# An attention loop in a fused kernel: two heads scored together, transposes and values staged later

### Which function is being tuned?

```python
    def _L0_xattn_ref(x, latents, ln_m_g, ln_m_b, ln_l_g, ln_l_b, Wq, Wkv, Wout):
        ...
        x = layer_norm(x, ln_m_g, ln_m_b)
        lat = layer_norm(latents, ln_l_g, ln_l_b)
        q = lat @ Wq
        kv_input = jnp.concatenate([x, lat], axis=1)
        kv = kv_input @ Wkv
        k, v = jnp.split(kv, 2, axis=-1)
        ...
        dots = jnp.einsum('bhid,bhjd->bhij', q, k) * scale
        attn = jax.nn.softmax(dots, axis=-1)
        out = jnp.einsum('bhij,bhjd->bhid', attn, v)
        ...
        return out @ Wout

    def _L0_ffn_ref(x, gate_w, w1, w3, w2):
        probs = jax.nn.softmax(jnp.einsum('btd,de->bte', x, gate_w), axis=-1)
        expert_weights, expert_indices = jax.lax.top_k(probs, TOP_K)
        expert_weights = expert_weights / expert_weights.sum(-1, keepdims=True)
        for i in range(E):
            wi = jnp.where(expert_indices == i, expert_weights, 0.0).sum(-1)
            h = jax.nn.silu(jnp.einsum('btd,df->btf', x, w1[i])) * jnp.einsum('btd,df->btf', x, w3[i])
            out = out + jnp.einsum('btf,fd->btd', h, w2[i]) * wi[..., None]
        return out
    x = x + _L0_xattn_ref(ctx_1024, _layernorm(x), ...)
    x = x + _L0_ffn_ref(_layernorm(x), ...)
```

### What does the change do?

Scores of two heads are issued alternately into two banks, with one maximum for both; the exponentials stay one by one. The probabilities are divided for both heads in one instruction, transposed six at a time, and copied by VectorE instead of ScalarE. The values follow two steps behind the scores, and the output projection of a batch is done for all eight pairs at once, in two lumps (`o`) in the second step of the next batch. The probabilities have two buffers, and the heads' outputs are kept for all pairs.

```diff
-        probs = sb("probs", [P, TPP, KC * P], fp32, attn)
+        probs = sb("probs", [P, 2, TPP, KC * P], fp32, attn)
...
-        oT = sb("oT", [P, 2, NQ], fp32r, attn)
+        oT = sb("oT", [P, PAIRS, 2, NQ], fp32r, attn)
...
-        PROJ, SCORE, TRANS, ACC, HEADS = banks[0:2], banks[2:4], banks[4:6], banks[6], banks[7]
+        psum = stack.enter_context(nc.psum_tensor("psum", [P, 8, 512], fp32))
+        banks = [psum[:, n, :] for n in range(8)]
+        SCORE = [psum[:, 2 * c:2 * c + 2, 0:NKV] for c in range(QC)]
+        TRANS = psum[:, 4:6, :].rearrange("p a n -> p (a n)")[:, 0:2 * KC * P]
+        PROJ = banks[6:8]
...
-        ITEMS = [[(1, "q"), (3, "k")] for _ in range(PAIRS)]
-        ITEMS[0] = [(0, ("v", 0, 1)), (1, "q"), (3, "k"), (3, ("v", 0, 2))]
+        ITEMS = [[(0, "av"), (1, "k"), (2, "q")] for _ in range(PAIRS)]
+        ITEMS[0] += [(3, ("v", 0, 1)), (3, ("v", 0, 2))]
+        ITEMS[1] += [(3, ("o", c)) for c in range(QC)]
         for c in range(KC):
-            ITEMS[1 + c] += [(3, ("v", 1, c))]
-        ITEMS[6] += [(3 + d, ("x", 0, d)) for d in range(DC)]
-        ITEMS[7] = [(1, "q"), (3, "k"), (3, ("v", 0, 0))]
+            ITEMS[2 + c] += [(3, ("v", 1, c))]
+        ITEMS[6] += [(3, ("x", 0, d)) for d in range(DC)]
+        ITEMS[7] = [(0, "av"), (2, "k"), (2, "q"), (3, ("v", 0, 0))]
...
-                    for j in range(TPP):
-                        pool.wait_ge(rinv_done, 2 * s + j // 2 + 1)
-                        nc.gpsimd.tensor_tensor(probs[:, j, 0:NKV], probs[:, j, 0:NKV],
-                                                rinv[:, q % 2, j:j + 1].broadcast_to([P, NKV]),
+                    for c in range(QC):
+                        pool.wait_ge(rinv_done, QC * s + c + 1)
+                        both_heads = probs[:, q % 2, 2 * c:2 * c + 2, 0:NKV]
+                        nc.gpsimd.tensor_tensor(both_heads, both_heads,
+                                                rinv[:, q % 2, 2 * c:2 * c + 2].unsqueeze(2).broadcast_to([P, 2, NKV]),
                                                 ALU.mult).then_inc(probs_ready, 1)
...
+            def exponentials(s, c, par):
+                act.wait_ge(max_done, QC * s + c + 1)
+                wait(act, trans_done, QC * (s - 2) + c + 1)
+                for h in range(2):
+                    j = 2 * c + h
+                    nc.scalar.activation(probs[:, par, j, 0:NKV], SCORE[c][:, h, :], ACT.Exp,
+                                         bias=negmax[:, par, j:j + 1],
+                                         accum_out=rowsum[:, par, j:j + 1]).then_inc(exp_done, 1)
...
+            def maxima(s, c, par):
+                dve.wait_ge(scores_done, 2 * (QC * s + c + 1))
+                nc.vector.tensor_reduce(negmax[:, par, 2 * c:2 * c + 2], SCORE[c], AX, ALU.max,
+                                        negate=True).then_inc(max_done, 1)
...
+            def transposed(s, c):
+                dve.wait_ge(trans_done, QC * s + c + 1)
+                wait(dve, av_done, 2 * s)
+                nc.vector.tensor_copy(probsT[:, :, :, c * P:(c + 1) * P].rearrange("p h k n -> p (h k) n"),
+                                      TRANS.rearrange("p (a n) -> p a n", n=P)).then_inc(pT_ready, 1)
...
+                if stage_on(b, q, 0):
+                    maxima(s, 0, q % 2)
+                between(0)
+                if stage_on(b, q, 1):
+                    transposed(s - 1, 0)
+                if stage_on(b, q, 0):
+                    reciprocal_sums(s, 0, q % 2)
+                for item in items[0]:
+                    heads_lo(b, q - 2, item)
+                for item in items[1]:
+                    evacuate(*item, s + 1, (q + 1) % 2)
+                between(1)
+                if stage_on(b, q, 0):
+                    maxima(s, 1, q % 2)
+                for item in items[2]:
+                    evacuate(*item, s + 1, (q + 1) % 2)
+                between(2)
+                if stage_on(b, q, 1):
+                    transposed(s - 1, 1)
                 if stage_on(b, q, 0):
                     reciprocal_sums(s, 1, q % 2)
+                for item in items[3]:
+                    evacuate(*item, s + 1, (q + 1) % 2)
...
-            def scores(b, q, j):
+            def scores(b, q, c):
                 s = b * PAIRS + q
-                t = s * TPP + j
-                h, c, par = j // 2, j % 2, q % 2
-                if j == 0:
+                par = q % 2
+                if c == 0:
                     pe.wait_ge(qk_ready, 2 * (s + 1))
-                wait(pe, exp_done, t - 1)
-                rows = slice(h * DH, (h + 1) * DH)
-                split_product(SCORE[j % 2][:, 0:NKV], lambda a: qT[rows, par, a, c * P:(c + 1) * P],
-                              lambda a: kT[rows, par, a, :], True, True).then_inc(scores_done, 1)
-            def transpose_probs(b, q, j):
+                wait(pe, exp_done, 2 * (QC * (s - 1) + c + 1))
+                for n, (a, a2) in enumerate(((0, 0), (0, 1), (1, 0))):
+                    for h in range(2):
+                        rows = slice(h * DH, (h + 1) * DH)
+                        ins = T.matmul(SCORE[c][:, h, :], qT[rows, par, a, c * P:(c + 1) * P], kT[rows, par, a2, :],
+                                       start=n == 0, stop=n == 2)
+                        if n == 2:
+                            ins.then_inc(scores_done, 1)
+            def transpose_probs(b, q, c):
                 s = b * PAIRS + q
-                pe.wait_ge(probs_ready, s * TPP + j + 1)
-                wait(pe, pT_ready, s * TPP + j - 1)
-                for c in range(KC):
-                    ins = T.transpose(TRANS[j % 2][:, c * P:(c + 1) * P], probs[:, j, c * P:(c + 1) * P],
-                                      ident[:, :])
+                pe.wait_ge(probs_ready, QC * s + c + 1)
+                wait(pe, pT_ready, QC * s + c)
+                for h in range(2):
+                    for k in range(KC):
+                        at = (h * KC + k) * P
+                        ins = T.transpose(TRANS[:, at:at + P], probs[:, q % 2, 2 * c + h, k * P:(k + 1) * P],
+                                          ident[:, :])
                 ins.then_inc(trans_done, 1)
...
+            def output_projection(dst, c, bb, pairs):
+                pe.wait_ge(wo_ready, 1)
+                for p in pairs:
+                    pe.wait_ge(oT_ready, PAIRS * bb + p + 1)
+                    ins = split_product(dst[:, 0:D], lambda a: oT[:, p, a, c * P:(c + 1) * P],
+                                        lambda a: wo_s[:, a, p, :], p == 0, p == PAIRS - 1, skip_group_check=True)
+                return ins
...
-                for j in range(TPP):
-                    if now:
-                        scores(b, q, j)
-                    if prev:
-                        transpose_probs(b, q - 1, j)
-                    if last and j == 1:
-                        output_projection(b, q - 2)
-                    if j == 1 and q % PAIRS == PAIRS - 1 and items[j]:
-                        pe.wait_ge(kvT_ready, DC * (items[j][0][3] + 1))
-                    for item in items[j]:
-                        project(*item, (q + 1) % PAIRS, lefts.pop(0))
-                    if prev and j == 3:
-                        v_times_probs(b, q - 1)
-                for item in items[4]:
-                    project(*item, 0, lefts.pop(0))
+                final = isinstance(b, int) and b == B - 1
+                if now:
+                    scores(b, q, 0)
+                for item in items[0]:
+                    v_times_probs(b, q - 2, item, lefts.pop(0))
+                if final and q == PAIRS + 1:
+                    for c in range(QC):
+                        output_projection(banks[c], c, B - 1, (PAIRS - 2,))
+                    for c in range(QC):
+                        output_projection(banks[c], c, B - 1, (PAIRS - 1,)).then_inc(last_out, 1)
+                if prev:
+                    transpose_probs(b, q - 1, 0)
+                for item in items[1]:
+                    project(*item, (q + 1) % PAIRS, lefts.pop(0))
+                if now:
+                    scores(b, q, 1)
+                if q % PAIRS == PAIRS - 1 and items[2]:
+                    pe.wait_ge(kvT_ready, DC * (items[2][0][3] + 1))
+                for item in items[2]:
+                    project(*item, (q + 1) % PAIRS, lefts.pop(0))
+                if final and q == PAIRS:
+                    pe.wait_ge(exp_done, TPP * B * PAIRS)
+                    for c in range(QC):
+                        output_projection(banks[c], c, B - 1, range(PAIRS - 2))
+                if prev:
+                    transpose_probs(b, q - 1, 1)
+                for item in items[3]:
+                    project(*item, (q + 1) % PAIRS, lefts.pop(0))
```

(146 more changed lines are left out.)

52 lines of the change are left out of this document (28 added, 24 removed), and 10 rows, old and new, of tables (ROUTE_AT, ROUTING).

### What did one profiled run look like?

How to read it: one execution, slowest core, us unless ns; L and a number is a source line. 1 busy time by engine, 2 the same in 40 slices (tenths; PEclk the granted TensorE clock), 3 DMA queues, 4 the chain that set the end, 5 groups by cost and what they waited for, 6 DMA issues and landing times.

```text
span 1127.9 us, 22892 instructions
## 1 busy us (share of the span) xinstructions
PE 1038.1 (92%) x6240; PEld 817.8 (73%) x6241; DVE 467.1 (41%) x1250; ACT 532.4 (47%) x1282; POOL 489.4 (43%) x615
## 2 busy tenths in 40 slices
PE   3999999999999999999999971599899999999994
PEld 2777777777777777777777741488788888888883
DVE  5344444443443443444434655133333333333331
ACT  4666666666666666666675540222122212222221
POOL 5356665665665665656655477011111111111111
PEclk9999999999999999999999965799999999999998
DMA  5515364535634544554545548746557558282113
GB/s 186 160 58 168 134 202 137 172 137 167 220 115 156 179 142 141 167 164 149 186 147 162 167 160 291 245 104 193 164 164 233 147 141 236 43 239 40 28 24 89
DMA packets 82627, 173.67 MB, mean 154 GB/s; under 512 B 6984, under 2 KB 52104, under 8 KB 82568
## 3 DMA queue, kind: packets, MB, share of 16 engines
q1 hardware_dynamic: 68152, 157.51, 43.1%
q0 software_dynamic: 7296, 9.47, 4.8%
q10 hardware_dynamic: 7152, 6.35, 2.1%
HBM read 92.26 MB, written 83.15 MB: 156 GB/s over the span
## 4 chain that ended last, share of the span: by engine, by line
PE 82%; DMA 7%; DVE 3%; issue 3%; ACT 2%; POOL 1%; DVEq 0%; SPq 0%; POOLq 0%; ACTq 0%
PE bank L196 60%; PE bank L1187 10%; PE bank L1201 7%; DMA W<-split_weights 7%; PE bank L1289 3%; DVE xin L838 1%; POOL slot_rows L530 1%; DVE negmax L949 1%; PE bank L1267 1%; DMA stage<-in_L_xattn_Wkv 1%; ACT probs L674 1%; PE bank L1135 0%; ACT kvT L616 0%; DMA split_weights<-stage 0%; POOL probs L543 0%
## 5 line engine op out<-in xcount | busy, mean ns | idle before, releaser
L543 POOL TENSOR_TENSOR probs<-probs,rinv 128x376 f32<-128x376 f32 x256 | 202.7, 813 | 181.3 <-DVE rinv L940 181.3
L196 PE MATMUL bank<-W,xgT 128*128 x960 | 238.4, 405 | 10.8 <-issue 8.8
L196 PEld LDWEIGHTS bank<-W,xgT 128*128 128x128 f32 x960 | 180.9, 192 | 53.5 <-issue 12.4
L599 POOL DMA_INDIRECT x_scratch<-y_sb,y_row x40 | 62.3, 1558 | 350.4 <-DVE y_sb L1086 350.4
L196 PE MATMUL bank<-kT,qT 64*128 64x376 f32 x768 | 199.8, 366 | 2.5 <-ACT probs L674 2.5
L667 ACT ACTIVATE probsT<-bank 128x384 f32<-128x384 f32 x256 | 125.2, 489 | 84.9 <-PE bank L1187 73.0
L196 PEld LDWEIGHTS bank<-kT,qT 64*128 64x128 f32 x768 | 119.7, 185 | 57.5 <-issue 43.0
L949 DVE TENSOR_REDUCE negmax<-bank 128x1 f32<-128x376 f32 x256 | 138.0, 542 | 53.5 <-PE bank L196 52.4
L674 ACT ACTIVATE probs<-bank,negmax 128x376 f32<-128x376 f32 x256 | 146.3, 571 | 9.1 <-DVE negmax L949 8.7
L1187 PE MATMUL bank<-ident,probs 128*128 128x128 f32 x768 | 141.6, 294 | 3.6 <-POOL probs L543 3.6
L448 POOL TENSOR_TENSOR stage<-stage 128x1024 fp32r<-128x1024 f32 x46 | 109.7, 2384 | 56.3 <-ACT stage L650 55.8
(11 more groups left out here) (147 smaller groups left out, 1159.0 us busy)
## 6 DMA issues: line engine op xcount, KB each, us to landing
split_weights<-stage SPq DMA_DIRECT2D x48, 1024.0 KB, 4.9
W<-split_weights SPq DMA_DIRECT2D x96, 512.0 KB, 4.7
stage<-in_L_ffn_w SPq DMA_DIRECT2D x48, 512.0 KB, 5.9
slot_rows<-filler SPq DMA_DIRECT2D x8, 2193.0 KB, 10.0
xg<-slot_rows ACTq DMA_DIRECT2D x40, 129.0 KB, 4.2
xin<-in_x SPq DMA_DIRECT2D x8, 256.0 KB, 3.5
stage<-in_L_xattn_Wkv SPq DMA_DIRECT2D x2, 1024.0 KB, 9.2
x<-in_x SPq DMA_DIRECT2D x8, 256.0 KB, 2.8
```

Of the source, the lines that this page charges most:

```text
L196: ins = nc.tensor.matmul(outp, stationary(a), moving(b), start=first and n == 0, stop=last and n == 2, **kw)
L543: nc.gpsimd.tensor_tensor(probs[:, j, 0:NKV], probs[:, j, 0:NKV], rinv[:, q % 2, j:j + 1].broadcast_to([P, NKV]), ALU.mult).then_inc(probs ...
L599: nc.gpsimd.indirect_dma_start(out=sum_dram, out_offset=bass.IndirectOffsetOnAxis(ap=y_row[:, par, :], axis=0), in_=y_sb[:, par, :], in_of ...
```

### How long did it take before?

| | before |
| --- | --- |
| median of 3 runs | 1128.03 us (1124.16 to 1131.86) |
| the profiled execution | 1129.68 us |
| span of its trace | 1127.9 us |
| TensorE (PE) busy | 1038.1 us, 92% |
| VectorE (DVE) busy | 467.1 us, 41% |
| ScalarE (ACT) busy | 532.4 us, 47% |
| GpSimd (POOL) busy | 489.4 us, 43% |
| attention stage | about 30 to 655 us of the span |

### What was predicted before the run?

TensorE was taken to bound the attention loop. From 1128 us, 101 us at most come off (91 scores, about 10 transposes) and 15 us of waits are added back: 1042 us, range 1012 to 1095.

### What happened to the run time?

Run time went down by 6.2%.

| | before | after |
| --- | --- | --- |
| median | 1128.85 us (4 runs) | 1061.31 us (4 runs, 1052.83 to 1072.95) |
| ratio | | 0.938, 95% interval 0.9279 to 0.9482 |
| span of the trace | 1127.9 us | 1071.2 us |
| TensorE busy | 1038.1 us, 92% | 955.0 us, 89% |
| VectorE busy | 467.1 us, 41% | 581.5 us, 54% |

The change makes the kernel 6.2% faster. The profiled execution of the kernel after is the longest of the four (1072.95 us at a mean granted clock of 0.941; the shortest took 1052.83 us at 0.963): it counts in the median and not in the ratio.

What follows compares the result with a forecast made beforehand.

Steps and rivals of the forecast that it cites:

- TensorE bounds the loop: Attention loop: TensorE is busy 458.87 of 460 us, so what counts is the work the change takes off it.
- The scores take half the time, 91 us in all: Score matmuls: with row halves side by side, six take about what three took; 91 of 182 us go.
- The alternation between the heads does it: Score matmuls: the new order alternates between heads on different row halves and banks, which may run side by side; 91 us.
- Transposes in a row save about 10 us: Transposes in the attention loop: six in a row should save about 10 us over 128 places.
- New waits take 15 us: Allowance for waits from VectorE's longer round trip, the weight pieces and the tail: 15 us off the gain.
- VectorE's longer round trip is the suspect: Attention loop: VectorE, at about 70% mean load, has maxima, copies and subtractions in one order; within the 15 us for waits.
- the weight piece as nearly a step long: Expert weights, one piece per step: conversion, subtraction and store take nearly a step already; within the 15 us for waits.
- The tail lengthens by a few microseconds: After the loop: values one step later lengthen the tail by a few microseconds; within the 15 us for waits.
- The way to the other side: Row halves do not overlap and VectorE stops TensorE 0.8 us in each of 64 steps: about 1170 us; slower, chance 0.07.

### Why was the prediction right, and which term was off?

The forecast was 1042 us with a range of 1012 to 1095; measured were 1061 us. The direction and the mechanism held; the allowance for waits was too small.

- **TensorE bounds the loop.** Right. It was busy for 459 of 460 us in the middle of the loop before, and what came off its work came off the time, as far as nothing new stopped it.
- **The scores take half the time, 91 us in all.** Right, and this is the main cause of the measured gain. Two heads' score matmuls, six in all, took 1.42 us before (twice 0.71) and take 0.72 us after; over 128 groups that is 90 us on TensorE. The part that belongs to the row halves was isolated: with both heads read from the same 64 rows and all else as after, six took 1.23 us and the kernel 1106.25 us, against 1061.31 us. So 65 us of TensorE's work, and 45 us of the time by the medians, come from two matmuls running side by side on the two halves of the array's rows. The other 24 us on TensorE come with six score matmuls in a row and no other work between: on the same rows, as in the kernel before, starts lie 0.17 us apart inside a group but 0.26 to 0.28 us apart at its two ends, and one group of six has two such ends where two groups of three have four. The Trainium skill says, in part 3, "Packing small matmuls — row/col tiling", of the page "TensorE: Matmul & The Clock Gate", that matmuls on distinct groups of rows run concurrently; the trace agrees, with 0.72 us against 1.23.
- **The alternation between the heads does it.** The forecast tied the overlap to the new order, which alternates between the heads; the alternation is not needed. Issued three and three, head after head, the six also took 0.72 us, and the kernel 1065.91 us, within the spread of the kernel after. What the runs leave is that both heads' matmuls stand next to each other: in the kernel before, the next score matmuls were those of the same head for the other half of the queries, or those of the other head behind transposes and projections. No run put such work between the heads in the kernel after, so what exactly keeps them from overlapping is not shown.
- **Transposes in a row save about 10 us.** Right in kind, too small: 0.77 us became 0.63 us for six, 18 us over 128 groups. What came off TensorE is 65 + 24 + 18 = 107 us; 101 was forecast.
- **New waits take 15 us.** This is the term that was mis-sized. Of 107 us, 67.5 arrived by the medians (1128.85 to 1061.31), and 39 were lost. In the profiled execution, the longest, it was 50 (the span went from 1127.9 to 1071.2 us). Of these, 24 are idle time of TensorE between the first and the last scores (27.3 of 569.1 us, against 3.3 of 632.3 before), about 20 a lower clock, and 5 the tail; both are told below. So waits alone cost 24 + 5 us, not 15.
- **VectorE's longer round trip is the suspect.** Its load rose as estimated (to 68%), but its order was not the first to stop TensorE. Once per batch TensorE waited 1.2 us for GpSimd's `z`, which stood behind the subtraction of a weight piece, and then 1.6 us for a bank until VectorE had written the low part of the next batch's rows; in the batch that was read, VectorE had been idle for 0.6 us before that work and did it without other work between. With `z` made earlier and the bank given free early both waits were gone, and the time stayed at 1060 to 1061 us: now ScalarE waited for the store of a weight piece, with the exponentials and heads behind it. With a second buffer for the weight piece on top it fell to 1042.28 us; TensorE's idle time between the first and the last scores fell from 30.3 to 16.5 us, and the clock in the middle of the loop rose from 0.98 to 1.00. So the two chains together hold 19 us of the median of the kernel after, and 11 of its shortest execution. The forecast did name the weight piece as nearly a step long (it stands in six of a batch's eight steps); what it missed is that the shortened step falls below that round: a piece that had to wait for the store followed the last one after about 8.6 us at the least, and the shorter steps of a batch took 6.8 to 7.7 us, where the shortest had taken 8.6 before.
- **The tail lengthens by a few microseconds.** Right: from the last scores to the first expert matmul it grew from 59.9 to 64.8 us.
- **The clock.** Not in the forecast. From the second of these waits on the granted clock fell to 0.50 for 6.8 us, and four groups there took 2.76, 1.47, 1.24 and 1.46 us in place of 1.45, 0.63, 0.72 and 1.20, 2.9 us more. In the profiled execution this happened in seven batches, by estimate about 20 us, as much as lies between the longest and the shortest execution (1072.95 us at a mean clock of 0.941, 1052.83 us at 0.963). The waits do not bring it every time: in the profiled execution with the heads' scores issued one after the other, the same two waits (1.18 and 1.60 us) stood in the same batch and the clock stayed at 1.00.
- **The way to the other side**, rows that do not overlap and a VectorE that stops TensorE in each step, did not occur. Without the overlap the kernel still took 2% less than before (1106.25 us).

With both chains shortened and the second buffer in place, TensorE's idle time between the first and the last scores (25.91 to 564.23 us) is 16.5 us, 13 more than before; with a tail that is 3.5 us longer than before (63.4 us) these make up, within the scatter of the runs, most of the 20 us that are still missing. What ends each of these small waits was not pursued.

### What carries over to other kernels?

Products with a short contraction gain when partners on the other half of the array's rows stand directly beside them (here in banks of their own); read from start to start whether six cost what three did. When a step gets shorter, list every round through other engines and the DMA that comes once per step (buffers with one copy, conversions in an engine's order ahead of critical work) and compare its length with the new step, not the old one. If a wait vanishes and the time stays, look at what released the next wait before giving the chain up: here two edits brought nothing until a second buffer for the weight piece was put on top of them (the buffer alone was not tried).

### What did the runs show of the hardware that was not expected?

- TensorE's matmuls were issued as three of one head, then three of the other, and yet they started in pairs 10 ns apart (282.892 and 282.902, 283.172 and 283.182, 283.342 and 283.352). With both heads on the same rows, starts lay 0.17 to 0.28 us apart, so each pair must be one matmul of each head: the second head's first matmul started ahead of the first head's second. The records do not name the head, but they show the semaphore that the third matmul of each head raises: in all 128 groups both raises stand on the last pair, at the fifth and the sixth start, where program order would have the third and the sixth. The page "TensorE: Matmul & The Clock Gate" of the Trainium skill, in the same part on packing, says that matmuls start and end in strict program order; for the starts of matmuls on different rows this trace does not agree; ends are modelled and cannot be compared.
- Around two waits of TensorE, of 1.19 and 1.62 us, the granted clock fell to 0.50 (1.2 GHz) for 6.8 us, with groups at about twice their time: the loss behind the waits (2.9 us) was as large as the waits (2.8 us). It is not a fixed price of these waits: with the heads' scores issued one after the other, waits of 1.18 and 1.60 us in the same batch left the clock at 1.00. What decides between the two is open.
